# Mixing r's input before its projection, working out weight addresses in one place, and issuing a store from ScalarE, in a mixture-of-experts and linear-attention kernel

### Which function is being tuned?

```python
x = x + 0.5 * ffn(layernorm(x))      # pass A
x = x + attn(layernorm(x))
x = x + 0.5 * ffn(layernorm(x))      # pass B

def attn(x):                         # xx is x one token earlier, zero at the first
    xk = x * mix_k + xx * (1 - mix_k)
    xv = x * mix_v + xx * (1 - mix_v)
    xr = x * mix_r + xx * (1 - mix_r)
    k, v, r = xk @ Wk.T, xv @ Wv.T, xr @ Wr.T
    kv = k * v
    state[t] = kv[t] + exp(time_decay) * state[t - 1]
    o[t] = r[t] * (time_first * kv[t] + state[t])
    return (layernorm(o) * ln_g + ln_b) @ Wo.T

def ffn(x):                          # swiglu(x, g, u, d) = (silu(x @ g.T) * (x @ u.T)) @ d.T
    scores = sigmoid(x @ gate_weight.T)            # 8 experts, the best 2 of each token
    w = 2.5 * top2(scores) / sum(top2(scores))
    return sum(w_e * swiglu(x, *expert[e])) + swiglu(x, *shared)   # experts 128 wide, shared 256
```

### Which lines change?

Five things are changed together.

1. The weights of r are no longer folded with the mixing. ScalarE scales the turned tokens by mix_r out of PSUM (`r_part`), VectorE adds the tokens before times one less mix_r (`r_mix`), and the result is split into high and low (`mix_hi`, `mix_lo`). `r_proj` then takes 6 matmuls for each half in place of 12.
2. For each quad, the address of every weight slice that its four blocks use is worked out right after the table's registers are loaded and before the wait for the quad's rows.
3. `y_store` is issued by ScalarE and no longer by SyncE.
4. The bank of the turned tokens is now released by `r_mix`, and the ring of split tokens by v's projection where it was r's. r_copy waits for mix_lo.
5. The scheduler's durations, gaps and leads are other numbers, so all orders may differ.

```diff
-    WINDOW, FULL, BESIDE = 3.413, 0.75, 0.7
+    WINDOW, FULL, BESIDE = 3.413, 0.75, 0.9
...
-    FIRST_A = 17.1
-    FIRST_T = 114.3
-    A_LEAD = 223.9
-    A_GAP = 35.3
-    E_LEAD = 62.0
-    B_LAG = 82.0
-    EB_LAG = 14.6
-    E_GAP = 6.6
-    EB_GAP = 4.0
-    G_LAG = 93.4
+    FIRST_A = 15.8
+    FIRST_T = 144.0
+    A_LEAD = 265.4
+    A_GAP = 28.5
+    E_LEAD = 83.5
+    B_LAG = 88.6
+    EB_LAG = 29.5
+    E_GAP = 4.9
+    EB_GAP = 4.2
+    G_LAG = 137.7
...
-            add("sp", "y_store", (f, g, q), 0.6, at + gap * q + 9, [("evac", key)], lag=3.6)
+            add("act", "y_store", (f, g, q), 0.55, at + gap * q + 9, [("evac", key)], lag=3.6)
...
-        add("pe", "r_proj", (s,), 5.3, at + 21, [("kv_proj", (s, KC - 1))])
+        for m in range(KC):
+            add("act", "r_part", (s, m), 0.6, at + 9.5 + m, [("turn2", (s,)), ("turn_hi", (s, m)), back("receive", s)])
+            add("dve", "r_mix", (s, m), 0.75, at + 14 + m, [("r_part", (s, m)), ("turn_lo", (s, m))])
+            add("act", "mix_hi", (s, m), 0.6, at + 15 + m, [("r_mix", (s, m)), back("r_proj", s)])
+            add("dve", "mix_lo", (s, m), 0.7, at + 16 + m, [("mix_hi", (s, m))])
+        add("pe", "r_proj", (s,), 2.65, at + 21,
+            [("kv_proj", (s, KC - 1))] + [("mix_lo", (s, m)) for m in range(KC)])
...
+                for j in range(4):
+                    for p in range(DOWN):
+                        for w in (w_hi, w_lo):
+                            nc.tensor.lower_ap(w[p][:, bass.ds(first[j], P)], for_matmul_weights=True)
                 expert_cols[key] = first
...
             def r_proj(s):
+                pe.wait_ge(mix_hi_done, val("mix_hi", s, KC - 1))
+                pe.wait_ge(mix_lo_done, val("mix_lo", s, KC - 1))
                 for m in range(KC):
-                    bank = bank_free("r_proj", (s,), m)
-                    project(s, bank, 2, m).then_inc(r_done, 1)
+                    bank, cols = bank_free("r_proj", (s,), m), slice(m * P, (m + 1) * P)
+                    for k in range(KC):
+                        nc.tensor.matmul(ps[:, bank, :], a_hi[:, 4, k, cols], r_h[:, k, :], start=(k == 0), stop=False)
+                        nc.tensor.matmul(ps[:, bank, :], a_hi[:, 4, k, cols], r_l[:, k, :], start=False, stop=False)
+                        mm = nc.tensor.matmul(ps[:, bank, :], a_lo[:, 4, k, cols], r_h[:, k, :], start=False,
+                                              stop=(k == KC - 1))
+                    mm.then_inc(r_done, 1)
...
+            def y_store(f, g, q):
+                n = quad_no[f, g, q]
+                act.wait_ge(evac_done, val("evac", "E", f, g, q, per=2))
+                act.dma_start(ys[f, g][4 * q * P:4 * (q + 1) * P, :].rearrange("(j p) c -> p j c", p=P),
+                             y_sb[:, n % N_Y]).then_inc(y_stored[n % N_Y], 16)
...
+            def r_part(s, m):
+                act.wait_ge(turned2, 2 * s + m + 1)
+                if s > 0:
+                    act.wait_ge(received, s)
+                nc.scalar.activation(r_sb[:, m, :], ps[:, bank_of("turn2", (s,), m), :], ACT.Copy,
+                                     scale=chan[:, MIX_R, m:m + 1]).then_inc(r_parted, 1)
...
+            def r_mix(s, m):
+
+                dve.wait_ge(r_parted, val("r_part", s, m))
+                dve.wait_ge(turned2, 2 * s + m + 1)
+                v.scalar_tensor_tensor(out=r_sb[:, m, 1:T], in0=ps[:, bank_of("turn2", (s,), m), 0:T - 1],
+                                       scalar=less_mix[:, m:m + 1], in1=r_sb[:, m, 1:T], op0=ALU.mult,
+                                       op1=ALU.add).then_inc(r_mixed, 1)
```

More of the change, by code:

```diff
@@ L276, in chunk @@
         key = (what, f, a, b)
-        add("pe", "gate_up", key, 3.3 if what == "E" else 2.75, at, after)
+        add("pe", "gate_up", key, 3.0 if what == "E" else 2.75, at, after)
         add("act", "silu", key, 0.6, at + 1.5, [("gate_up", key)])
@@ L293, in experts @@
         for q in range(QUADS[f, g]):
-            add("sp", "fetch", (f, g, q), 5.9, at - 10 + gap * q,
+            add("sp", "fetch", (f, g, q), 5.7, at - 10 + gap * q,
                 [("tails", (f, g)), ("table_out", (f, g))] + scattered, lag=1.8)
@@ L325, in schedule @@
         for m in range(KC):
-            add("act", "turn_hi", (s, m), 0.6, at + 9 + m, [("turn2", (s,))] + ([("r_proj", (s - N_XC,))] if s >= N_XC else []))
-            add("dve", "turn_lo", (s, m), 0.7, at + 10 + m, [("turn_hi", (s, m))])
+            add("act", "turn_hi", (s, m), 0.6, at + 9 + m, [("turn2", (s,))] + ([("kv_proj", (s - N_XC, KC - 1))] if s >= N_XC else []))
+            add("dve", "turn_lo", (s, m), 0.7, at + 10 + m, [("turn_hi", (s, m)), ("r_part", (s, m))])
         for m in range(KC):
@@ L345, in schedule @@
         add("dve", "stats_o", (s,), 2.1, at + 32, [("scan_turn", (s,)), back("rstd_o", s)])
-        add("pool", "rstd_o", (s,), 0.75, at + 34, [("stats_o", (s,)), back("out_resid", s)])
+        add("pool", "rstd_o", (s,), 1.1, at + 34, [("stats_o", (s,)), back("out_resid", s)])
         add("pe", "out_proj", (s,), 2.7, at + 33, [("o_lo", (s,)), ("o_hi", (s,)), ("w_lo", (5, 0))])
@@ L391, in frees @@
             gone(("gate_up", key), "bank", 1)
-        elif name == "turn_lo":
+        elif name == "r_mix":
             gone(("turn2", key[:1]), "bank", key[1])
@@ L478, in program @@
         w_lo = [sb(f"w_lo{p}", [P, NCH * P], F16) for p in range(DOWN)] + [sb("wd_lo", [P, 2, NCH * P], F16)]
-        a_hi = sb("a_hi", [P, 3, 2, KC, C], F16)
-        a_lo = sb("a_lo", [P, 3, 2, KC, C], F16)
+        a_hi = sb("a_hi", [P, 5, KC, C], F16)
+        a_lo = sb("a_lo", [P, 5, KC, C], F16)
+        r_h = sb("r_h", [P, KC, T], F16)
+        r_l = sb("r_l", [P, KC, T], F16)
         ao_hi = sb("ao_hi", [P, KC, C], F16)
         ao_lo = sb("ao_lo", [P, KC, C], F16)
-        mixing = sb("mixing", [P, 3, 2, KC])
+        mixing = sb("mixing", [P, 2, 2, KC])
+        less_mix = sb("less_mix", [P, KC])
         r_both = sb("r_both", [P, KC, 2, NE], F16)
@@ L613, in program @@
         mixing_done = sem("mixing_done")
+        r_parted, r_mixed, mix_hi_done, mix_lo_done = (sem("r_parted"), sem("r_mixed"), sem("mix_hi_done"),
+                                                       sem("mix_lo_done"))
         k_done, v_done, r_done = sem("k_done"), sem("v_done"), sem("r_done")
@@ L629, in released @@
             if name == "turn2":
-                return turn_lo_done, val("turn_lo", *key, b)
+                return r_mixed, val("r_mix", *key, b)
             if name == "kv_proj":
@@ L709, in fetch @@
                         .then_inc(xq_in[n % N_XQ], 16)
[L711 to L715, removed]
             def store(s):
@@ L719, in store @@
                 sp.dma_start(out_tok[s], acc[:, s]).then_inc(stored, 16)
-            do = {"load": load, "turn_rows": turn_rows, "tails": tails, "fetch": fetch,
-                  "y_store": y_store, "store": store}
+            do = {"load": load, "turn_rows": turn_rows, "tails": tails, "fetch": fetch, "store": store}
             tasks = order["sp"]
@@ L956, in project @@
                 cols, n = slice(m * P, (m + 1) * P), s % N_XC
[L957 to L972, removed]
+                for part, to, tok in ((0, ps[:, bank, :], slice(0, T)), (1, ps[:, bank, 1:T], slice(0, T - 1))):
+                    w = 2 * which + part
+                    for k in range(KC):
+                        hi, lo = xc_h[:, n, k, tok], xc_l[:, n, k, tok]
+                        nc.tensor.matmul(to, a_hi[:, w, k, cols], hi, start=(part == 0 and k == 0), stop=False,
+                                         skip_group_check=True)
+                        nc.tensor.matmul(to, a_hi[:, w, k, cols], lo, start=False, stop=False, skip_group_check=True)
+                        mm = nc.tensor.matmul(to, a_lo[:, w, k, cols], hi, start=False,
+                                              stop=(part == 1 and k == KC - 1), skip_group_check=True)
                 return mm
@@ L1070, in split_hi @@
                     act.wait_ge(attn_in, 16)
-                    act.wait_ge(mixing_done, 2)
-                    for which in range(3):
+                    act.wait_ge(mixing_done, 3)
+                    for which in range(2):
                         for part in range(2):
                             for k in range(KC):
-                                ins = nc.scalar.activation(a_hi[:, which, part, k, :], a_stage[:, which, k, :], ACT.Copy,
-                                                           scale=mixing[:, which, part, k:k + 1])
-                    ins.then_inc(w_hi_done, 1)
+                                nc.scalar.activation(a_hi[:, 2 * which + part, k, :], a_stage[:, which, k, :], ACT.Copy,
+                                                     scale=mixing[:, which, part, k:k + 1])
+                    nc.scalar.activation(a_hi[:, 4], a_stage[:, 2], ACT.Copy, scale=W_SCALE).then_inc(w_hi_done, 1)
                 else:
@@ L1127, in turn_hi, with mix_hi @@
```

(50 more changed lines are left out.)

### What does the profiler show before the change?

How to read it: one execution, slowest core, us unless ns; L and a number is a source line. 1 busy time by engine, 2 the same in 40 slices (tenths; PEclk the granted TensorE clock), 3 DMA queues, 4 the chain that set the end, 5 groups by cost and what they waited for, 6 DMA issues and landing times.

```text
span 1291.5 us, 28331 instructions
## 1 busy us (share of the span) xinstructions
PE 1042.8 (81%) x8816; PEld 714.9 (55%) x8816; DVE 829.3 (64%) x2520; ACT 457.3 (35%) x819; POOL 714.7 (55%) x684
## 2 busy tenths in 40 slices
PE   1788699978898999789997979985899877698560
PEld 0466466744466666357664466755567444467450
DVE  5965668577779567766767854666576777642242
ACT  6334245422235444324432135342345223223230
POOL 2846752378873335777348781257842775530264
PEclk9989899997899999899997989997999988899795
DMA  9869985443375654469743577679744533477794
GB/s 289 222 122 211 243 163 131 98 121 98 119 151 104 164 128 144 142 142 211 168 136 110 163 149 171 155 205 183 181 107 132 143 110 90 118 154 170 185 262 131
DMA packets 340521, 201.00 MB, mean 156 GB/s; under 512 B 255904, under 2 KB 322592, under 8 KB 340256
## 3 DMA queue, kind: packets, MB, share of 16 engines
q1 hardware_dynamic: 314944, 131.94, 43.4%
q0 software_dynamic: 24576, 67.14, 20.4%
q10 hardware_dynamic: 864, 0.12, 0.1%
HBM read 47.05 MB, written 93.32 MB: 109 GB/s over the span
## 4 chain that ended last, share of the span: by engine, by line
POOL 30%; issue 22%; PE 20%; SPq 9%; DMA 8%; DVE 7%; ACT 3%; POOLq 0%; ACTq 0%; DVEq 0%
POOL y_got L800 13%; SPq L707 6%; POOL xsA L782 6%; POOL xsB L782 5%; PE ps L865 3%; PE ps L869 2%; PE ps L867 2%; DMA y_got<-ysA,y_pos 2%; DMA y_got<-ysB,y_pos 2%; POOL rstd L756 2%; PE ps L889 2%; POOL acc L808 2%; SPq L680 2%; POOL p_exp L773 2%; PE ps L891 1%
## 5 line engine op out<-in xcount | busy, mean ns | idle before, releaser
L865 PE MATMUL ps<-xq,w_hi 128*128 128x128 f16 x1280 | 263.3, 227 | 50.3 <-DMA xq<-xsB 28.1
L867 PE MATMUL ps<-xq,w_hi 128*128 128x128 f16 x1280 | 262.3, 227 | 0.0
L869 PE MATMUL ps<-xq,w_lo 128*128 128x128 f16 x1280 | 261.6, 226 | 0.0
L889 PE MATMUL ps<-wd_hi,hid_h 128*128 128x256 f16 (+1 forms) x576 | 164.2, 285 | 64.8 <-DVE hid_l L1213 29.5
L1234 DVE SCALAR_TENSOR_TENSOR acc<-y_got,share,acc 128x256 f32<-128x256 f32 x256 | 113.3, 484 | 136.0 <-DMA y_got<-ysB,y_pos 67.3
L800 POOL DMA_INDIRECT y_got<-ysB,y_pos x128 | 131.3, 1026 | 113.6 <-DMA ysB<-y_sb 70.6
L1095 ACT CAST hid_h<-hid 128x512 f16<-128x512 f32 x144 | 88.9, 619 | 294.7 <-DVE hid L1206 283.9
L782 POOL DMA_INDIRECT xsA<-rows,pos x128 | 137.2, 1072 | 97.7 <-DVE pos L1365 59.8
L865 PEld LDWEIGHTS ps<-xq,w_hi 128*128 x1280 | 129.5, 101 | 80.8 <-issue 62.4
L782 POOL DMA_INDIRECT xsB<-rows,pos x128 | 129.3, 1010 | 64.9 <-issue 35.6
L891 PE MATMUL ps<-wd_hi,hid_l 128*128 128x256 f16 (+1 forms) x576 | 164.9, 286 | 0.0
(11 more groups left out here) (150 smaller groups left out, 2218.0 us busy)
## 6 DMA issues: line engine op xcount, KB each, us to landing
ysA<-y_sb SPq DMA_DIRECT2D x40, 512.0 KB, 3.5
ysB<-y_sb SPq DMA_DIRECT2D x40, 512.0 KB, 3.6
acc<-in_x_dram SPq DMA_DIRECT2D x16, 512.0 KB, 5.3
out_dram<-acc SPq DMA_DIRECT2D x16, 512.0 KB, 3.5
xsA<-zeros SPq DMA_DIRECT2D x36, 128.0 KB
xsB<-zeros SPq DMA_DIRECT2D x36, 128.0 KB
acc<-in_w_chunks_dram SPq DMA_DIRECT2D x10, 384.0 KB, 8.5
xq<-xsA SPq DMA_TRANSPOSE x160
```

Of the source, the lines that this page charges most:

```text
L865: nc.tensor.matmul(half, w_hi[2 * k + b][:, cols], hi, start=(j == 0 and k == 0), stop=False, skip_group_check=True)
L867: nc.tensor.matmul(half, w_hi[2 * k + b][:, cols], lo, start=False, stop=False, skip_group_check=True)
L869: mm = nc.tensor.matmul(half, w_lo[2 * k + b][:, cols], hi, start=False, stop=(j == 3 and k == KC - 1), skip_group_check=True)
L889: nc.tensor.matmul(half, hid_h[:, b, tok], w_hi[DOWN][:, :, cols], start=(first and j % 2 == 0), stop=False, skip_group_check=True)
```

### What were the times without the change?

| what | before |
|---|---|
| time, median of 3 runs | 1294.95 us (1294.62 to 1298.04) |
| the profiled execution: its own time, and its span | 1293.77 us, 1291.5 us |
| TensorE matmul busy | 1042.8 us (81%), mean granted clock 0.916 |
| VectorE busy | 829.3 us (64%) |
| ScalarE busy | 457.3 us (35%) |
| GpSimd busy | 714.7 us (55%) |
| ScalarE copying half of the turned tokens out of PSUM (xc_h) | 32 times, 594 ns each |
| VectorE subtracting in PSUM for the low part (xc_l) | 32 times, 684 ns each |
| SyncE issuing a quad's store (ysA and ysB) | 80 times, 512 KB each |
| SyncE issuing a transposing fetch (xq) | a group of 160 for each pass |

### What was predicted before the run?

The prediction took TensorE and the chains feeding it to bound the kernel from about 130 to 1160 us. It summed 28 + 6 + 9 - 5 = 38 us of gain, so 1257 us, between 1228 and 1283 with 8 chances in 10.

### Did it help?

The kernel after took 1235.64 us (median of 4 runs, 1224.56 to 1237.21), the kernel before 1295.15 us (4 runs, 1294.62 to 1298.04). That is 59.5 us less between the medians. The profiled execution took 1236.12 us with a span of 1234.0 us.

What follows compares the result with a forecast made beforehand.

Steps and rivals of the forecast that it cites:

- the new order: Strongest counter-case: new order, longer chain to r and late stores open TensorE waits beyond 42 us saved; about 1305 us; slower 0.07.
- TensorE bounds the middle: From about 130 to 1160 us TensorE and its feeding chains bound the kernel; TensorE busy 121 of 130 us in one stretch.
- r's projection: Largest term: r's projection loses 12 of 24 matmuls a sequence, 42 us off TensorE, of which 28 us were counted.
- extra work on ScalarE and VectorE: Four added operations a sequence on each engine, some 38 and 45 us, mostly in free time; counted as minus 5 us.
- The addresses: Weight-address arithmetic of the quads doesn't shrink but moves ahead of the wait for rows, out of the matmuls; 6 us.
- The store: Quads' stores off SyncE: late quads gain 0.7 to 1 us each, earlier fetches aren't held behind a waiting store; 9 us.
- the end stays: The kernel's ends, before 130 us and after 1207 us, should stay as they were.

### Why the time came inside the predicted range, and why the reasons were mostly wrong

The direction and the range held: 1257 us was predicted, between 1228 and 1283, and 1235.64 us was measured. The gain was 59.5 us and not 38, and most of it has a cause that the sum did not hold. That the time fell inside the range was luck: with everything changed that the sum counted, and the tasks placed by the old numbers, the kernel took 1288.77 us, which lies outside it.

**The main cause is the order of the tasks, set by the scheduler's new numbers.** With the new numbers alone the kernel before took 1267.66 us, 27 us less, with every instruction the same. With everything changed but the numbers it took 1288.77 us, 6 us less. So the numbers are worth 27 us by themselves and 53 us once the work is changed. 27 and 6 make 33 us and not 59.5: 26 us come only from both together. In the profiled executions the joint part (17 us there) lies behind the attention, in pass B's last groups: from the attention's last output to the end it took 190 us before, 199 with the numbers alone, 195 with the rest alone and 185 with both. No run splits it further.

Both sides of the numbers count. With those that place pass A put back, the kernel took 28 us more; with those that place pass B put back, 33 us more. In the kernel after, the first sequence of the third and of the fourth group of pass A enters the attention 37 and 74 us earlier than before, and the attention's stops between groups, 117 and 131 us, shrink to 53 and 43 us. With pass A's numbers put back the first stop was 119 us again, but the attention ended only 11 us later; pass B's third group was fetched 31 us later. With pass B's numbers put back the attention ended 26 us later: a small operation on GpSimd that its last sequence needs came at 1032.66 us, behind 24 of pass B's gathers, and not at 954.72 us, before them. In the kernel before it stood behind gathers too, but cost at most 7 us there, so this one wait explains that run and not the whole gain. The prediction named the new order only as a way to lose time.

**"TensorE bounds the middle" was wrong.** The prediction read 121 busy us of 130 as a bound. With only the addresses worked out ahead, TensorE was busy for 43 us less and the time fell by 6.9 us; its waits on fetched rows grew from 38.7 to 52.2 us. The attention did not move either: the tokens of the third group's first sequence, which come 26 us behind that stretch, were turned at 542.66 us where it was 543.05 us. The chain that ended last gave a hint: GpSimd had 30% of it, TensorE 20%. The Trainium skill, page "Perfetto Trace Analysis", section "Optimization Strategies", says that where the matmul engine idles on others, the engines that block the critical path are to be optimized. By that rule the queue of GpSimd and what stands in it came first. The runs agree in so far as placing mattered more than TensorE's work: putting back pass B's numbers alone, with every engine's work as it was, cost 33 us, and ScalarE then stood idle for 22.39 us until GpSimd's operation was done.

**r's projection was mis-sized.** The prediction counted 28 us of the 42 us of matmul time that it took off TensorE. Halving the matmuls is there in the trace (192 of 384), but with r folded into its weights again the changed kernel took 1250.81 us, so the part is worth 15 us, its extra work on ScalarE and VectorE included. The prediction's own sum for it was 28 - 5 = 23 us.

**The addresses: the local effect was taken far too small, and its worth about right.** This is the arithmetic that finds the weights of a quad's experts. The prediction said that it doesn't shrink but only moves, and counted 6 us. It does shrink: a quad's gate and up products had 28 register operations of 32 ns and 4 of 37 ns on TensorE's queue (28 x 0.032 + 4 x 0.037 = 1.04 us); after, 6 of 74 ns stand ahead of them (0.44 us). With nothing else changed the quads' stretches shrink by 36 us, from 290 to 254 us in all. But only 6.9 us of it arrive in the old order, and 1.4 us, inside the noise, in the new one. The 6 us that were counted came out near by luck: 36 us were saved and most of them given back as waits, neither of which the prediction gave as its reason.

**The store was mis-sized.** Issuing the quads' stores from ScalarE was counted at 9 us; with SyncE issuing them again the kernel took 1240.19 us, 4.6 us more, with overlapping intervals. SyncE's wait of 120.4 us for evacuations did vanish, but its queue now waits 147.3 us for a group's counts. Idle time moved to another wait. The Trainium skill, page "Trainium Kernel Development and Optimization", section "Key Constraints", says that issuing from several queues only saves the sequencer's issue time, since all share the same DMA engines. The trace agrees as far as it goes: the bytes stayed (201.00 MB before, 200.85 MB after) and the gain is a few us, not told apart from nothing.

**That the end stays was about right, though not for every order.** From the attention's last output to the end it was 190 us before and 185 us after. But it was 199 us with the new numbers alone: the last sequence's rows then waited 55 us in SyncE's queue behind the third group's fetches, where they waited 39 us in the kernel after and not at all in the kernel before. At the start the first sequence's tokens were turned at 175 us, 9 us later than before.

### What carries over to other kernels?

A busy share of 90% on one engine (here 121 of 130 us) need not be a bound: with 43 us of TensorE's work gone the time fell by 7. Each of its tasks hangs on a chain through other engines' in-order queues, so follow one item, here a sequence, through the stages, and look for the longest stop between two of them. When a diff changes estimates that fix the order at build time, cost the order as a change of its own; run it alone and run the rest without it. A short operation that the critical chain needs, placed behind a row of long ones, can wait for the whole row; how much that costs depends on when its other inputs are ready (26 us in one order here, at most 7 in another).

### What was unexpected of the hardware?

Register operations between matmuls show up in TensorE's pace. Two timelines of a quad's start, both with matmuls of 0.22 us and no wait on data; before, where the pace breaks at each new address:

```profile
602.79 0.22 PE L865 MATMUL ps<-xq,w_hi 128*128 128x128 f16 x1
602.84 0.22 PE L867 MATMUL ps<-xq,w_hi 128*128 128x128 f16 x1
603.05 0.22 PE L869 MATMUL ps<-xq,w_lo 128*128 128x128 f16 x1
603.17 0.23 PE L865 MATMUL ps<-xq,w_hi 128*128 128x128 f16 x1
```

and after:

```profile
627.31 0.22 PE L874 MATMUL ps<-xq,w_hi 128*128 128x128 f16 x1
627.36 0.22 PE L876 MATMUL ps<-xq,w_hi 128*128 128x128 f16 x1
627.42 0.22 PE L878 MATMUL ps<-xq,w_lo 128*128 128x128 f16 x1
```

Starts lie 0.05, 0.21 and 0.12 us apart in the first and 0.05 to 0.06 us in the second. A whole quad takes 4.04 us there and 2.84 us here. Of the 80 quads of the kernel before 23 took under 2.9 us as well, among them one that began at 624.23 us right behind 5 us of matmuls at a steady pace, so the operations seem to cost nothing where the sequencer could work ahead; that was not tried by itself. With the addresses alone worked out ahead, the quads gained 36 us and the time fell by 6.9 us.
